# AdaLN block (attention and MLP, fp32 split in two): attention by query block, in written-out orders per engine

**Trace summary.** The page is one execution under the profiler, slowest core; times in us unless marked ns, Lnnn a source line. Parts: engine busy times, 40 slices in busy tenths (PEclk is TensorE's granted clock), DMA queues, the critical chain, the costliest instruction groups (busy, mean ns, idle before and its releaser), DMA issues.

```text
span 368.8 us, 4656 instructions; the slowest of 8 cores (364.9 to 368.8 us)
## 1 busy us (share of the span) xinstructions
PE 321.4 (87%) x1660; PEld 269.4 (73%) x1660; DVE 269.0 (73%) x437; ACT 162.8 (44%) x300; POOL 107.4 (29%) x60
## 2 busy tenths in 40 slices
PE   4029787798889979995999999999999999999994
PEld 1019676666667879664998888888888888888883
DVE  3687889759996998689767777777865666666525
ACT  2143131453544973602366544455445455544420
POOL 0229987892930493584100000000000000000002
PEclk9999998999969995597699999999999999999999
DMA  7999777894384045592128777878675456610002
GB/s 201 295 345 298 263 277 257 311 307 154 114 283 174 2 171 191 179 371 70 48 65 299 258 235 231 247 262 248 242 255 171 171 177 190 202 60 0 2 0 114
DMA packets 20330, 71.35 MB, mean 193 GB/s; under 512 B 2642, under 2 KB 2642, under 8 KB 20308
## 3 DMA queue, kind: packets, MB, share of 16 engines
q1 hardware_dynamic: 20308, 71.07, 58.2%
HBM read 70.01 MB, written 1.05 MB: 193 GB/s over the span
## 4 chain that ended last, share of the span: by engine, by line
PE 64%; DVE 22%; DVEq 3%; DMA 3%; issue 3%; ACT 2%; POOL 2%; SPq 0%; ACTq 0%
PE ps L1007 20%; DVE raw L569 11%; PE ps L1008 10%; PE ps L796 8%; PE ps L797 8%; PE ps L798 8%; PE ps L1020 3%; DMA x_sb<-x_in 3%; POOL ht_l L328 2%; DVE x_sb L706 1%; DVE ht_h L616 1%; PE ps L1022 1%; DVE pt_l L661 1%; PE ps L910 1%; PE ps L909 1%
## 5 line engine op out<-in xcount | busy, mean ns | idle before, releaser
L1007 PE MATMUL ps<-h,mlp_w 128*128 128x512 f32 x312 | 110.9, 398 | 0.0
L1008 PE MATMUL ps<-h,mlp_w 128*128 128x256 f32 x312 | 87.6, 281 | 0.0
L748 DVE TENSOR_TENSOR mlp_w<-raw,mlp_w 128x1024 fp32r<-128x1024 f32 x60 | 73.4, 1224 | 14.8 <-ACT mlp_w L376 14.7
L569 DVE SCALAR_TENSOR_TENSOR raw<-raw,s_row 128x1024 f32<-128x1024 f32 x43 | 74.3, 1753 | 0.0
L1007 PEld LDWEIGHTS ps<-h,mlp_w 128*128 128x128 f32 x312 | 58.6, 188 | 14.3
L376 ACT CAST mlp_w<-raw 128x1024 fp32r<-128x1024 f32 x65 | 67.5, 1045 | 0.0
L1008 PEld LDWEIGHTS ps<-h,mlp_w 128*128 128x128 f32 x312 | 58.9, 189 | 0.7
L360 POOL TENSOR_TENSOR y_sb<-y_sb,x_sb 128x512 f32<-128x512 f32 x2 | 2.6, 1281 | 178.6 <-DVE y_sb L786 178.6
L304 POOL TENSOR_TENSOR aw_l<-raw,aw_h 128x1024 fp32r<-128x1024 f32 x16 | 46.2, 2899 | 13.9 <-ACT aw_h L376 13.9
L796 PE MATMUL ps<-ht_h,aw_h 128*128 128x256 f32 (+1 forms) x64 | 23.9, 373 | 11.6 <-POOL ht_l L328 11.6
L796 PE MATMUL ps<-mlp_w,a_h 128*128 128x512 f32 x84 | 33.1, 394 | 0.0
(11 more groups left out here) (150 smaller groups left out, 607.6 us busy)
## 6 DMA issues: line engine op xcount, KB each, us to landing
raw<-w_mlp SPq DMA_DIRECT2D x65, 512.0 KB, 4.8
raw<-w_mod SPq DMA_DIRECT2D x48, 512.0 KB, 5.7
raw<-w_qk SPq DMA_DIRECT2D x8, 512.0 KB, 9.8
x_sb<-x_in SPq DMA_DIRECT2D x4, 512.0 KB, 6.8
raw<-w_v SPq DMA_DIRECT2D x4, 512.0 KB, 6.5
raw<-w_o SPq DMA_DIRECT2D x4, 512.0 KB, 6.4
y_out<-y_sb SPq DMA_DIRECT2D x4, 256.0 KB, 2.1
ga_row<-key_pos SPq DMA_DIRECT2D x1, 256.0 KB, 7.6
```

The costliest lines, as they stand in the source:

```text
L569: V.scalar_tensor_tensor(out=t, in0=t, scalar=1.0, in1=s_row[:], op0=ALU.mult, op1=ALU.mult, accum_out=mod_c[:, j, k:k + 1]).then_inc(mod_ ...
L748: V.tensor_tensor(lo, slot(("w", n)), hi.bitcast(F32), ALU.subtract).then_inc(lo_dve, 1)
L1007: mm(ps[:, bank, :], wh[:, c], h2[:, k].rearrange("p s a t -> p (s a t)"), start=k == 0, stop=False)
L1008: last = mm(pair_half(ps[:, bank, :], 0), wl[:, c], h2[:, k, :, 0, :], start=False, stop=k == DK - 1)
```

**Old kernel.**

| | before |
|---|---|
| time, median of 3 runs | 370.81 us (370.17 to 379.46) |
| profiled execution: span of the slowest core | 368.8 us |
| TensorE busy | 321.4 us (87%) |
| VectorE busy | 269.0 us (73%) |
| ScalarE busy | 162.8 us (44%) |
| GpSimd busy | 107.4 us (29%) |
| chain that ended last | PE 64%, DVE 22%, DVE queue 3%, DMA 3%, issue 3% |
| modulation on VectorE (L569), 43 of them | 74.3 us, mean 1753 ns |
| GpSimd weight remainders (L304), first 16 | 46.2 us, mean 2899 ns |

**Task.**

```python
def reference(L0_attn_x, L0_attn_w_qkv, L0_attn_b_qkv, L0_attn_w_o, L0_attn_b_o, L0_ffn_W_gate, L0_ffn_W_up, L0_ffn_W_down, L0_c, L0_wmod):
...
        qkv = x @ w_qkv.T + b_qkv
        q, k, v = jnp.split(qkv, 3, axis=-1)
...
        scores = jnp.einsum('bhfc,bhtc->bhft', k, q)
        causal = jnp.triu(jnp.ones((s, s), dtype=bool))
        scores = jnp.where(causal[None, None], scores, MASKED_BIAS)
        attn = jax.nn.softmax(scores, axis=-2)
        vals = jnp.einsum('bhft,bhfc->bhtc', attn, v)
        vals = vals.transpose(0, 2, 1, 3).reshape(b, s, PART)
        out = vals @ w_o.T + b_o
...
        h = gate * up
        y = jnp.einsum('tf,df->td', h, W_down)
...
    mod = (_silu(L0_c) @ L0_wmod).reshape(L0_c.shape[0], 6, 1, -1)
    sa, ca, ga, sb, cb, gb = (mod[:, 0], mod[:, 1], mod[:, 2], mod[:, 3], mod[:, 4], mod[:, 5])
    ga = (2 * (ga >= 0) - 1) * jnp.maximum(jnp.abs(ga), 0.25)
    gb = (2 * (gb >= 0) - 1) * jnp.maximum(jnp.abs(gb), 0.25)
    h = _layernorm(x, axis=-1) * (1 + ca) + sa
    x = x + ga * _L0_attn_ref(h, L0_attn_w_qkv, L0_attn_b_qkv, L0_attn_w_o, L0_attn_b_o)
    h = _layernorm(x, axis=-1) * (1 + cb) + sb
    x = x + gb * _L0_ffn_ref(h, L0_ffn_W_gate, L0_ffn_W_up, L0_ffn_W_down)
    return x
```

**Modification.**

- Attention works in 12 units instead of 8 heads: four units hold two heads each of the first query block (2 x 256 keys), eight hold one head of the second (512 keys). The mask, the maximum, the exponents, the transposes and the products go by unit.
- O projection, residual and second layer norm of the first query block stand between units of the second; its MLP input is made before the second block's O projection.
- In the Q/K stage VectorE makes the remainders of weights and activations; ScalarE writes the high part of the activations itself. GpSimd keeps 6 weight remainders (12 to 17), and takes the 8 tiles of the attention gate (before: 5 modulation tiles in all, now 12).
- The three attention gate tiles that came within the Q/K stage now come after it; 8 modulations of VectorE read silu(c) from PSUM.
- Mask constants, the normalisation of x by halves, and the buffers are rearranged; the order on each engine is written out call by call.

```diff
-PT_RING = 3
-
-XN_ACT = (1, 3)
+PT_RING = 4
+
+UNITS = [(0, (0, 2)), (0, (1, 3)), (0, (4, 6)), (0, (5, 7))] + [(1, (_h,)) for _h in range(HEADS)]
+N_UNITS = len(UNITS)
+N_EARLY = 4
+
+XN_ACT = (1,)
...
 for _k in range(DK):
-    STREAM += [("w", _k), ("mod", (CA, _k)), ("mod", (SA, _k))]
-    if _k >= DK - GA_EARLY:
-        STREAM.append(("mod", (GA, _k - DK + GA_EARLY)))
+    STREAM += [("mod", (CA, _k)), ("mod", (SA, _k)), ("w", _k)]
 STREAM += [("w", V0 + n) for n in range(N_V)]
-STREAM += [("mod", (GA, k)) for k in range(GA_EARLY, DK)]
-BEFORE_O = 11
-STREAM += NORM2[:BEFORE_O]
+for _k in range(DK):
+    STREAM += [("mod", (GA, _k)), NORM2[_k]]
 STREAM += [("w", O0 + n) for n in range(N_O)]
-STREAM += NORM2[BEFORE_O:]
+STREAM += NORM2[DK:]
...
-def lo_on_pool(n):
-
-    return n < MLP0 + EARLY_MLP
+LO_BY_POOL = [12, 13, 14, 15, 16, 17]
+LO_BY_VECTOR = list(range(N_QK)) + [8, 9, 10, 11, 18, 19, 20] + list(range(MLP0 + EARLY_MLP, MLP0 + N_MLP))
...
+            tail_diagonal(0)
+            multiply_mod(2)
+            multiply_mod(3)
+            multiply_mod(4)
+            tail_diagonal(1)
+            multiply_mod(5)
+            multiply_mod(6)
+            multiply_mod(7)
+            weight_lo(12)
+            weight_lo(13)
+            multiply_mod(8)
+            tail_diagonal(2)
+            gates_bounded()
+            join_values(0)
+            join_values(1)
...
+                A(ht_h[:, k, :], ps[:, 6 + k % 2, :], ACT.Identity, bias=mod_c[:, SA, k:k + 1],
                   scale=mod_c[:, CA, k:k + 1]).then_inc(ht_evac, 1)
...
+            exponents(4)
+            weight_hi(13)
+            value_hi(3)
+            exponents(5)
+            tail_sum()
+            probs_hi(3)
+            normalise_values(0)
...
+                s = s_row[:]
+                if n in PSUM_MODS:
+                    if n == PSUM_MODS[0]:
+                        dve.wait_ge(s_copied, 1)
+                    s = ps[:, S_BANK:S_BANK + 2, :].rearrange("p b c -> p (b c)")
+                V.scalar_tensor_tensor(out=t, in0=t, scalar=1.0, in1=s, op0=ALU.mult, op1=ALU.mult,
                                        accum_out=mod_c[:, j, k:k + 1]).then_inc(mod_read, 1)
...
-            mod1(0)
             for k in range(DK):
+                mod1(k)
+                weight_lo(k)
                 dve.wait_ge(ht_evac, k + 1)
-                V.tensor_copy(ht_h[:, k, :], h_tmp[:, k % 2, :]).then_inc(h_hi, 1)
-                if k + 1 < DK:
-                    mod1(k + 1)
-                    if k + 1 >= DK - GA_EARLY:
-                        mods(1)
-
-            dve.wait_ge(small_loaded, 64)
-            for s in range(OWN):
-                V.tensor_scalar(mask[:, s, :], kpos[:, EARLY * s:EARLY * s + EARLY], qpos[:, s:s + 1], None, ALU.is_gt)
-            for p in range(PAIRS):
+                V.tensor_tensor(ht_l[:, k, :], h_tmp[:, k % 2, :], ht_h[:, k, :].bitcast(F32), ALU.subtract
+                                ).then_inc(h_lo, 1)
+
...
+            def mask_scores(u):
+                s, heads = UNITS[u]
+                bank = ps[:, u % 2, :]
+                dve.wait_ge(sc_full, u + 1)
+                if s:
+                    V.copy_predicated(bank[:, EARLY:], mask[:, 2, :], neg_col[:].to_broadcast([P, EARLY])
+                                      ).then_inc(masked, 1)
+                else:
+                    V.copy_predicated(bank, mask[:, 0:2, :].rearrange("p a k -> p (a k)"),
+                                      neg_col[:].to_broadcast([P, 2 * EARLY])).then_inc(masked, 1)
+
+            def row_max(u):
+                s, heads = UNITS[u]
+                bank = ps[:, u % 2, :]
+                dve.wait_ge(masked, u + 1)
+                if s:
+                    V.tensor_reduce(neg_m[:, u, 0:1], bank, AX.X, ALU.max, negate=True).then_inc(negm_ready, 1)
+                else:
+                    V.tensor_reduce(neg_pair[:, u, :, 0], bank.rearrange("p (a k) -> p a k", a=2), AX.X, ALU.max,
+                                    negate=True)
+                    V.drain()
+
+                    V.tensor_reduce(neg_m[:, u, :], neg_pair[:, u], AX.X, ALU.min).then_inc(negm_ready, 1)
...
+            probs_lo(6)
+            probs_lo(7)
+            transposed_values_lo(0)
+            mask_scores(10)
+            modulate(27)
+            mask_scores(11)
+            row_max(10)
+            probs_lo(8)
+            row_max(11)
+            residual_scale(0, 0)
+            residual_add(0, 0)
+            probs_lo(9)
+            denominators(7)
+            residual_scale(0, 1)
+            residual_add(0, 1)
+            denominators(8)
+            residual_stats(0, 0)
+            denominators(9)
+            residual_stats(0, 1)
             normalise(0)
-            for dh in range(2):
-                residual(1, dh)
+            probs_lo(10)
+            probs_lo(11)
             mlp_input(0)
-            for dh in range(2):
-                row_stats(1, dh)
+            mlp_input_lo(0, 0)
+            mlp_input_lo(0, 2)
+            denominators(10)
+            denominators(11)
+            transposed_values_lo(1)
...
+            def scores(u):
+                s, heads = UNITS[u]
+                if u < 2:
+                    pe.wait_ge(q_lo, 2 * u + 2)
+                else:
+                    pe.wait_ge(exp_done, u - 1)
+                pe.wait_ge(k_lo, heads[-1] // 2 + 1)
+                n = S // len(heads)
+                for i, h in enumerate(heads):
+                    p, rows, c = h // 2, slice(HD * (h % 2), HD * (h % 2) + HD), slice(P * s, P * s + P)
+                    last = three(ps[:, u % 2, n * i:n * i + n], q_h[rows, p, c], q_l[rows, p, c], k_h[rows, p, 0:n],
+                                 k_l[rows, p, 0:n], True, True)
...
+            scores(10)
+            values_transpose(0)
+            output_bias(0, 0)
+            probs_transpose(8)
+            probs_transpose(9)
+            scores(11)
+            output_products(0, 0, 0)
+            output_bias(0, 1)
+            output_products(0, 0, 1)
+            output_products(0, 1, 0)
+            output_products(0, 1, 1)
+            head_values(6)
+            head_values(7)
+            head_values(8)
+            head_values(9)
+            probs_transpose(10)
+            probs_transpose(11)
+            mlp_transpose(0, 0)
+            mlp_transpose(0, 1)
+            values_transpose(1)
+            head_values(10)
+            head_values(11)
+            output_bias(1, 0)
+            output_products(1, 0, 0)
+            values_transpose(2)
+            output_bias(1, 1)
+            output_products(1, 1, 0)
+            output_products(1, 0, 1)
+            output_products(1, 1, 1)
+            block_product(0, 0)
+            block_product(1, 0)
+            block_product(2, 0)
+            mlp_transpose(1, 0)
+            mlp_transpose(1, 1)
+            block_product(3, 0)
+            block_product(0, 1)
+            block_product(1, 1)
+            block_product(2, 1)
+            block_product(3, 1)
...
```

More of the change, by code:

```diff
@@ L334, in _ @@
             multiply_mod(1)
[L335 to L356, removed]
+            tail_diagonal(0)
[13 more added lines that the diff above has]
+            join_values(1)
+            tail_diagonal(3)
+            join_values(2)
+            join_values(3)
+            multiply_mod(9)
+            weight_lo(14)
+            weight_lo(15)
+            join_values(4)
+            join_values(5)
+            multiply_mod(10)
+            multiply_mod(11)
+            join_values(6)
+            join_values(7)
+            join_values(8)
+            join_values(9)
+            join_values(10)
+            join_values(11)
+            weight_lo(16)
+            weight_lo(17)
             for u in (0, 2):
@@ new lines, in denominator_sums, with probs_hi @@
+            def denominator_sums(u):
+                act.wait_ge(exp_done, u + 1)
+                for i in range(2):
+                    last = A(den[:, u, i:i + 1], tail_e[:, u, i:i + 1], ACT.Identity, bias=sums[:, u, i:i + 1],
+                             scale=float(TAIL_KEYS))
+                last.then_inc(den_sum, 1)
+            def probs_hi(u):
+                act.wait_ge(pt_full, u + 1)
+                if u >= PT_RING:
+                    act.wait_ge(pv_full, u - PT_RING + 1)
+                COPY(pt_h[:, u % PT_RING, :], ps[:, 2 + u % 2, :]).then_inc(pt_hi, 1)
@@ L453, in transposed_values_hi @@
                 last.then_inc(vt_hi, 1)
+            weight_hi(8)
+            weight_hi(9)
+            weight_hi(10)
+            sum_mod(0)
+            key_hi(0)
+            key_hi(1)
+            query_hi(0)
+            query_hi(1)
+            query_hi(2)
+            query_hi(3)
+            key_hi(2)
+            key_hi(3)
+            sum_mod(1)
+            weight_hi(11)
+            exponents(0)
+            silu_to_psum()
             value_hi(0)
-            exponents(0)
+            exponents(1)
@@ L496, in _ @@
```

(197 more changed lines are left out.)

622 lines of the change are left out of this document (285 added, 337 removed).

**After the run.** Run time went down by 3.7%.

The changed kernel takes 357.83 us (median; 356.43 to 363.52), the kernel before 372.76 us over the same comparison. The ratio is 0.9627, 95% interval 0.9555 to 0.9699: faster by 3.7%. By the ratio the gain is an estimated 13.8 us of 370.8, and not the 14.9 us between the medians.

What follows compares the result with a forecast made beforehand. The prediction took TensorE to bound the end, in an MLP left alone, and gains to come where it waits for VectorE and GpSimd: 370.8 - 9 (Q/K steps) - 13 (overlap and clock) = 349 us, range 337 to 360.

Steps and rivals of the forecast that it cites:

- The Q/K steps: From 27.5 to 76 us: about 39.5 us instead of 48.5, minus 9, with TensorE taking over as the bound.
- The modulation: VectorE instruction in the Q/K projection: from 2.05 us beside GpSimd's subtractions to about 1.2 us.
- VectorE's work in attention: From 76 to 175 us: about even, four modulations and small instructions lost, seven weight remainders (8 us) gained.
- the seven added weight remainders: VectorE, 76 to 175 us: weight remainders gained there, 8 us in all, each estimated at 1.2 us.
- The overlap of O projection and second norm with the second block's softmax: From 76 to 175 us: first query block's work runs during the second's softmax, clock rises somewhat, minus 13 us.
- the 18 us between 157 and 175 us: Stretch with TensorE busy 13.68 us, most of which was to hide other work through the overlap.
- The strongest way to the other side: Fixed orders on four engines stall: attention grows 20 us, about 382 us; slower by over 2% given 0.05.

**Why the prediction was right in its direction and too large.**

In this part the middle stage is the stretch between the last Q/K product and the first full MLP tile product: V, attention, O projection, second norm and the first MLP tiles. Stage times are means over the eight cores unless a line says otherwise.

The forecast was a gain of 22 us, to 349 us, with a range of 337 to 360; measured are 357.83 us, near the slow end.

The main cause of the measured gain (372.76 to 357.83 us, ratio 0.9627) is the Q/K stage. On the mean of the cores the last Q/K product starts at 61.1 us instead of 73.0, 12 of the 18 us that the mean core gains. Most of it is that GpSimd no longer makes the remainders there, next to VectorE: with this part of the change alone (ScalarE writing the high part of the activations, as it goes with it) the last Q/K product came 7.8 us sooner and the kernel took 364.02 us (ratio 0.9783), and with only this part taken back it came 7.3 us later and the kernel took 361.99 us. The other 4 to 5 us belong to what else was changed in the stage. Taking the three gate tiles out of it and putting the modulation tiles ahead of the weight, on top of the remainders, brought the steps from 42.6 to 37.6 us; no run separates these two.

What is pushed out of the Q/K stage has to find a place. With the complete Q/K part on the old attention the kernel took 375.11 us, 1.3% longer than before: the three gate modulations came to stand behind the last head, directly ahead of the second norm, where four in a row took 11.3 us, and TensorE of the slowest core ran at 1.2 GHz from 100 to 125 us. With the remainders alone, and VectorE as busy in the middle stage as before (98.7 against 98.8 us), the gain had arrived in full. So the loss is one of order and clock; that the new attention's lighter VectorE was needed to keep the gain is not shown.

**The Q/K steps were forecast to fall by 9 us, until TensorE bounds them.** Right in its mechanism. They fell from 47.3 to 37.4 us, and TensorE is busy 37.86 of 37.90 us, with the DMA share at 0.98 beside it. The modulation went from 2048 to 1221 ns, as forecast. Giving only the remainders back to GpSimd brought the modulation to 2728 ns and GpSimd to 40.90 of 40.90 us. The Trainium skill, GPSIMD Engine Reference, section 1. Specifications, says that GpSimd's SBUF interfaces are shared with VectorE and that VectorE instructions with two SBUF inputs contend for them. The trace agrees: the modulation has two SBUF inputs, and took 2048 and 2728 ns beside GpSimd's subtractions and 1221 ns without them. What the forecast left out are 2.1 us ahead of the first product (4.1 between the two slowest cores; no term of the sum had them, so this part of the total is luck), where the chain had a GpSimd subtraction of 2.18 us and now has one of 0.70 on VectorE.

**VectorE's work in attention was forecast as about even.** Wrong, on the good side: 98.8 us busy became 81.6. The forecast counted the seven added weight remainders at 1.2 us each, which held, and gave no number to the modulations that would run at their short time. From 76 to 195 us they stand as, first before, then changed,

```profile
L569 DVE SCALAR_TENSOR_TENSOR raw<-raw,s_row 128x1024 f32<-128x1024 f32 x16 | 28.7, 1824 | 0.0
L701 DVE SCALAR_TENSOR_TENSOR raw<-raw,ps 128x1024 f32<-128x1024 f32 x8 | 9.5, 1216 | 2.2 <-DMA raw<-w_mod 1.9 <-ACT ps L451 0.3
L701 DVE SCALAR_TENSOR_TENSOR raw<-raw,s_row 128x1024 f32<-128x1024 f32 x5 | 7.8, 1555 | 0.1
```

The eight with one factor in PSUM stay at 1210 to 1222 ns although GpSimd multiplies beside most of them. Of the five with both factors in SBUF four took 1205 to 1226 ns and one, beside two GpSimd multiplications, 2911. The modulations lost 11 us; the rest of the relief lies in smaller instructions, which fell by more than the remainders added. No run shows what this relief is worth in time: TensorE's idle time in the middle stage hardly changed with it.

**The overlap of O projection and second norm with the second block's softmax, with a somewhat higher clock, was forecast at 13 us.** This is the step that failed. The measured gain of the middle stage is 6.1 us on the mean core and 1.0 between the two slowest cores. The forecast took the 18 us between 157 and 175 us as time to be hidden, but TensorE was busy for 13.68 of them, so at most 4.3 were idle, and the rest of the 13 us would have had to come from the clock. And the idle time did not go: 13.4 us before, 12.0 after. It sits elsewhere, as TensorE's waits on the slowest core in the middle stage show (us in total, times, longest), of before:

```profile
PE ps L878 <- DVE pt_l L661: 6.0, 2, 3.5
PE ps L1020 <- POOL h L349: 3.3, 1, 3.3
PE ps L878 <- ACT tail_e L426: 2.2, 2, 1.7
```

and after:

```profile
PE ps L1018 <- DVE aw_l L707: 4.4, 1, 4.4
PE ps L1129 <- POOL diag L333: 2.0, 1, 2.0
PE ps L1191 <- DVE xn L844: 1.8, 2, 1.0
PE ps L1212 <- DVE h L851: 1.4, 1, 1.4
PE ps L1138 <- POOL mod_c L325: 1.3, 1, 1.3
```

The waits for the probabilities' remainders and the MLP input's are gone or shorter; a wait of 4.4 us ahead of the first V product and several of 1 to 2 us are new. What the rewrite did gain is clock: time at 1.2 GHz in the middle stage fell from 36.5 to 19.7 us in the mean. An estimate from these numbers: if TensorE does half its work per microsecond then, 16.8 us less of it are worth up to 8.4. Its busy time fell by 4.7 us, from 106.4 to 101.7; with 1.4 us less idle time that is the 6.1. That the reordering is what raised the clock fits these numbers, and it does not hang on the remainders: with these given back to GpSimd the middle stage took 111.4 us, with 16.6 at low clock. But no run has the new attention on the whole old Q/K stage, so the 6.1 us are read from the stages and not from an experiment of their own. Extra products in three pauses brought low clock down further, to 11.0 us, and idle time from 12.0 to 8.2. The Trainium skill, TensorE: Matmul & The Clock Gate, Part 1, section What's actually happening, says that the gate's ratio is set by how busy the array has been recently; the trace agrees, with 19.7 us at low clock against 11.0. Which pause costs which core its clock is not settled.

**The forecast worked with one core's stages.** The metric is the slowest of eight. Before, the middle stage took 119.1 to 120.5 us by core, with 33 to 39 us at low clock on each. Now that time is 11 to 31 us and the stage 110.4 to 119.1. The mean core gains 18.0 us against the 22 forecast; the slowest gains 14.5.

**The strongest way to the other side was a fixed order that stalls.** It did not happen in this order, but it is real: moving five calls in it cost 8.6 us (366.47 us), with a wait of up to 5.8 us for one GpSimd diagonal and 10 us more at low clock in the mean. Two suspects for the rest of the forecast 13 us were cleared: loading sixteen modulation tiles by halves, so that they arrive sooner, left 357.08 us, and moving the one ScalarE call that delays the keys left 356.56 us.

**What to carry to other kernels.**

Where VectorE instructions with two SBUF inputs run beside GpSimd, price the pair, not the engine: giving GpSimd's subtractions to a VectorE that was nearly as busy (39.7 against 41.3 us) made the stage shorter, 42.6 us instead of 47.3. Before pricing overlap, count the bottleneck engine's idle time in the stretch to be hidden; that is its ceiling, except for what the clock gives back, and the two are better priced apart. And a stage that ends earlier is worth only what the next can take: ask what work was pushed out of it, onto which engine and to which place in its order, and look at all cores, since the slowest one is the time.

**What the hardware showed that was not expected.**

- On core 4 the multiplication of 128 x 1024 fp32 took 1210 to 1222 ns eight times with one factor in PSUM, and GpSimd's own multiplications beside it 2.4 us each. With both factors in SBUF it took 1205 to 1226 ns four times and 2911 ns the one time that two GpSimd multiplications ran beside it; on the other cores the longest took 2908 to 2922 ns.
- Eight cores with the same program spent between 11 and 31 us of the middle stage at 1.2 GHz, with no die set apart, and this spread is 8 us of time. In the kernel before it was 33 to 39 us.
- A gain in one stage can be lost in the next, partly to the clock: with the complete Q/K part on the old attention the last Q/K product came 12.7 us sooner, and the middle stage grew by 13.2 us. Of these 7.7 are idle time of TensorE (13.4 to 21.1 us) and 5.5 busy time, with 56.4 us at low clock instead of 36.5.
